# Shorter chains between engines in a two-layer attention kernel, and one conversion moved to VectorE

**Profile.** One profiled execution on the slowest core, in us unless ns is written; L12 is line 12 of the kernel. 1 busy time (PEld: TensorE's weight loads), 2 busy tenths in 40 slices (PEclk: granted clock), 3 DMA queues, 4 the chain that ended last, 5 costly groups with the idle time before them and its releaser, 6 DMA issues.

```text
span 256.2 us, 4635 instructions
## 1 busy us (share of the span) xinstructions
PE 238.8 (93%) x1707; PEld 151.1 (59%) x1707; DVE 179.4 (70%) x334; ACT 161.9 (63%) x271; POOL 74.4 (29%) x115
## 2 busy tenths in 40 slices
PE   5899999879988889989999999999999999999994
PEld 2577877534333456442564475267468777878883
DVE  0659888789997888989699998986932612324035
ACT  2167766697217978968986797798673666352420
POOL 4434788560003023200903900920640100000000
PEclk9999999999999999999999999999999999999999
DMA  7999791000000000000000000000000000200204
GB/s 213 346 383 228 179 307 64 0 3 0 3 1 0 0 0 3 0 0 4 3 0 0 3 0 4 0 3 0 0 4 0 0 0 0 84 0 6 79 0 164
DMA packets 11873, 13.32 MB, mean 52 GB/s; under 512 B 2789, under 2 KB 10853, under 8 KB 11621
## 3 DMA queue, kind: packets, MB, share of 16 engines
q1 hardware_dynamic: 11852, 13.05, 17.0%
HBM read 10.95 MB, written 2.10 MB: 51 GB/s over the span
## 4 chain that ended last, share of the span: by engine, by line
PE 57%; DVE 16%; issue 3%; POOL 2%; ACT 1%; DVEq 0%; POOLq 0%
PE ps L890 18%; DVE big L1640 6%; PE ps L975 5%; PE ps L720 5%; PE ps L765 5%; PE ps L798 4%; PE ps L829 4%; DVE big L1716 4%; PE ps L742 4%; PE ps L810 2%; PE ps L731 1%; PE ps L754 1%; PE ps L780 1%; PE ps L352 1%; PE ps L818 1%
## 5 line engine op out<-in xcount | busy, mean ns | idle before, releaser
L1716 DVE SCALAR_TENSOR_TENSOR big<-big,mask 128x1024 f32<-128x1024 f32 x40 | 49.6, 1298 | 0.0
L1214 ACT ACTIVATE big<-ps,shift_c 128x1024 f32<-128x1024 f32 x40 | 42.8, 1114 | 6.1 <-PE ps L765 5.1
L1198 ACT ACTIVATE big<-ps,b1e 128x512 fp8e4<-128x512 f32 x32 | 21.9, 687 | 27.6 <-PE ps L890 27.6
L1442 POOL TENSOR_TENSOR x_sb<-x_sb,borow 128x256 f32<-128x256 f32 x16 | 19.6, 1250 | 36.2 <-DVE big L1716 36.2
L890 PE MATMUL ps<-big_r,w1eh 128*128 128x512 f32 x96 | 26.6, 399 | 0.2 <-issue 0.2
L1830 DVE TENSOR_TENSOR big<-ps,big 128x256 f16<-128x256 f32 x16 | 6.8, 424 | 21.1 <-PE ps L975 20.3
L765 PE MATMUL ps<-r,kz 32*128 32x512 f32 x128 | 21.0, 640 | 0.0
L1640 DVE TENSOR_SCALAR_CACHE_REDUCE big<-ps,b1i 128x1024 f32<-128x1024 f32 (+1 forms) x17 | 19.6, 1219 | 0.5 <-PE ps L670 0.5
L890 PEld LDWEIGHTS ps<-big_r,w1eh 128*128 128x128 f32 x96 | 17.5, 188 | 4.2 <-issue 0.6
L670 PE MATMUL ps<-r 128*128 128x512 bf16 x64 | 16.0, 381 | 2.2 <-DVE big L1640 2.0
L332 POOL TENSOR_TENSOR nmean<-st,minus 128x4 f32<-128x4 f32 x12 | 3.4, 284 | 50.2 <-DVE st L319 50.2
(11 more groups left out here) (191 smaller groups left out, 465.1 us busy)
## 6 DMA issues: line engine op xcount, KB each, us to landing
x_sb<-x SPq DMA_DIRECT2D x4, 512.0 KB, 6.5
big<-w SPq DMA_DIRECT2D x2, 1024.0 KB, 10.2
out<-r SPq DMA_DIRECT2D x3, 512.0 KB, 3.0
big<-maskT SPq DMA_DIRECT2D x1, 1024.0 KB, 11.1
big<-w_1T SPq DMA_DIRECT2D x1, 1024.0 KB, 6.9
w1e_sb<-w_1T SPq DMA_DIRECT2D x1, 1024.0 KB, 8.0
big<-maskT SPq DMA_DIRECT2D x4, 208.0 KB
wq_sb<-wq1T SPq DMA_DIRECT2D x1, 512.0 KB
```

The lines of the kernel that those rows point to most:

```text
L1198: nc.scalar.activation(h8[:, blk % 2, m, :], ps[:, relu_bank(m, blk), :], ACT.Relu, bias=b1e[:, m:m + 1], saturate=False).then_inc(f_h8, 1)
L1214: nc.scalar.activation(es[:, u], ps[:, 2 * (u % 2):2 * (u % 2) + 2, :], ACT.Exp, scale=HD ** -0.5, bias=shift_c[:]).then_inc(t_exp, 1)
L1442: nc.gpsimd.tensor_tensor(x_sb[:, t, :], x_sb[:, t, :], borow[:], ALU.add).then_inc(x_bo, 1)
L1716: nc.vector.scalar_tensor_tensor(out=es[:, u], in0=es[:, u], scalar=CAP, in1=mask[:, 1 if u < 2 else 0, TB * blk:TB * (blk + 1)].unsqueeze ...
```

**Starting point.**

| what | value |
|---|---|
| median of 3 runs | 257.56 us |
| profiled execution, time | 258.15 us |
| profiled execution, span | 256.2 us |
| busy: TensorE / VectorE / ScalarE / GpSimd | 238.8 / 179.4 / 161.9 / 74.4 us |
| share of the last chain: TensorE / VectorE | 57% / 16% |
| eviction of the hidden layer (L1640) | 17 instructions, 19.6 us busy |

**Computes.**

```python
x = x + xattn0(layernorm(x), ctx)          # Q K^T softmax V, one head
x = x + ffn0(layernorm(x))                 # quantised, below
x = x + xattn1(layernorm(x), ctx, mask)    # 16 heads
x = x + ffn1(layernorm(x))

def quant_act_uint8(x):                    # one scale for the whole tensor
    s = max(max(x), EPS) / 255
    return clip(round(x / s), 0, 255) * s, s
def quant_linear(x, w, b):
    xq, s_in = quant_act_uint8(x)
    wq, s_w = quant_weight_int8_perchannel(w)
    return einsum('btd,fd->btf', xq, wq) + round(b / (s_in * s_w)) * s_in * s_w
def ffn0(x):
    h = relu(quant_linear(x, w1, b1))      # 256 -> 1024
    return quant_linear(h, w2, b2)         # 1024 -> 256
```

**Change tried.** It does five things. The keys of the first attention are copied out in two halves, and the next product takes the half of the contraction that is there. The turned input of blocks 0 and 1 goes to separate PSUM halves, ScalarE copies one half of each and VectorE the other. The rounding of the bias `b1i` moves from VectorE to GpSimd. Unit 0 of the hidden layer is evicted in two halves, one for each block, and the maximum over the units is scaled and reduced in two operations instead of three. Unit 1 of block 2 is converted by VectorE instead of ScalarE, between the ReLU of the second half of block 1 and the residual of block 0.

```diff
-DVE_INT = ((0, 1, 2), (0, 4), (0, 4), ())
+DVE_INT = ((0, 1, 2), (0, 4), (0, 1, 4), ())
...
+        def turned_input(blk, c):
+            k, at = (((0, 0), (1, 0)), ((5, 0), (3, 0)), ((0, 0), (0, 1)), ((5, 0), (5, 1)))[blk][c]
+            return ps[:, k, :].bitcast(BF16)[:, TB * at:TB * (at + 1)]
...
                 for k in range(DC):
                     last = mm(bank(1 + m, B * NK), wk0_sb[:, k, m * P:(m + 1) * P], ctx_sb[:, k, :],
                               start=(k == 0), stop=(k == DC - 1))
-            last.then_inc(p_k, 1)
+                last.then_inc(p_k, 1)
...
-            pe.wait_ge(p_ke, 1)
             pe.wait_ge(g_cent, 1)
-            for m in range(DC):
-                for k in range(DC):
+            for k in range(DC):
+                pe.wait_ge(p_ke, k + 1)
+                for m in range(DC):
                     last = mm(bank(4 + m, B * NK), wq0_sb[:, k, m * P:(m + 1) * P], k0T[:, k, :],
...
-            act.wait_ge(p_k, 1)
-            nc.scalar.copy(k0T, ps[:, 1:1 + DC, 0:B * NK]).then_inc(p_ke, 1)
+            for m in range(DC):
+                act.wait_ge(p_k, m + 1)
+                nc.scalar.copy(k0T[:, m, :], ps[:, 1 + m, 0:B * NK]).then_inc(p_ke, 1)
...
             for pair in range(NBLK // 2):
-                for h in range(1 if pair == 0 else 2):
+                for h in range(2):
                     blk = 2 * pair + h
                     act.wait_ge(b_T, blk + 1)
-                    nc.scalar.copy(xqT[:, :, TB * blk:TB * (blk + 1)],
-                                   ps[:, 5 * h, :].bitcast(BF16).rearrange("p (c t) -> p c t", c=DC)).then_inc(b_xqT, 1)
+                    if pair == 0:
+                        nc.scalar.copy(xqT[:, 0, TB * blk:TB * (blk + 1)], turned_input(blk, 0)).then_inc(b_xqT, 1)
+                    else:
...
             nc.gpsimd.tensor_scalar(s1w[:], sw1[:], sc[:, 2:3], None, ALU.mult).then_inc(w_unit, 1)
+            pool.wait_ge(w_bias, 3)
+            nc.gpsimd.tensor_scalar(b1i[:], b1i[:], sc[:, 3:4], RN, ALU.mult, ALU.add).then_inc(w_unit, 1)
+            pool.wait_ge(w_unit, 2)
+            nc.gpsimd.tensor_scalar(b1i[:], b1i[:], -RN, None, ALU.add).then_inc(w_unit, 1)
...
-            dve.wait_ge(b_T, 2)
-            nc.vector.tensor_copy(xqT[:, :, TB:2 * TB], ps[:, 5, :].bitcast(BF16).rearrange("p (c t) -> p c t", c=DC)
-                                  ).then_inc(b_xqTv, 1)
-
-            link(nc.vector.tensor_scalar(b1i[:], b1i[:], sc[:, 3:4], RN, ALU.mult, ALU.add))
-            link(nc.vector.tensor_scalar(b1i[:], b1i[:], -RN, None, ALU.add))
+            for blk in range(2):
+                dve.wait_ge(b_T, blk + 1)
+                nc.vector.tensor_copy(xqT[:, 1, TB * blk:TB * (blk + 1)], turned_input(blk, 1)).then_inc(b_xqTv, 1)
+
+            dve.wait_ge(w_unit, 3)
...
-            for u in range(2 * FC - 1):
+            hidden_max(0, 0, 1)
+            hidden_max(0, 1, 1)
+            for u in range(1, 2 * FC - 1):
                 hidden_max(u)
...
-            link(nc.vector.tensor_reduce(hm8[:], hmx[:], AX_X, ALU.max))
-            link(nc.vector.tensor_tensor(hm8[:], hm8[:], s1w[:], ALU.mult))
-            nc.vector.tensor_reduce(sc[:, 0:1], hm8[:], AX_X, ALU.max).then_inc(s_col, 1)
+            link(nc.vector.tensor_tensor(hm8[:], hmx[:], s1w[:].unsqueeze(2).broadcast_to((P, FC, 3)), ALU.mult))
+            nc.vector.tensor_reduce(sc[:, 0:1], hm8[:].rearrange("p m h -> p (m h)"), AX_X, ALU.max).then_inc(s_col, 1)
...
             quantised(1, 1)
+            hidden_int(2, 1)
             added(0)
```

More of the change, by code:

```diff
@@ L176, in layers_kernel @@
         s1w, b1i = sb("s1w", [P, FC]), sb("b1i", [P, FC])
-        hmx, hm8 = sb("hmx", [P, FC, 3]), sb("hm8", [P, FC])
+        hmx, hm8 = sb("hmx", [P, FC, 3]), sb("hm8", [P, FC, 3])
         sc2 = sb("sc2", [P, FC])
@@ L643, in input_turn @@
                 pe.wait_ge(b_xqa if blk // 2 else b_xq, blk % 2 + 1)
[L644 to L648, removed]
+                if blk > 1:
+                    pe.wait_ge(b_xqT, blk - 1)
                 for c in range(DC):
                     for j in range(TPB):
-                        last = nc.tensor.transpose(o[:, c, j * P:(j + 1) * P], xq[:, TPB * blk + j, c * P:(c + 1) * P],
-                                                   idb[:])
+                        last = nc.tensor.transpose(turned_input(blk, c)[:, j * P:(j + 1) * P],
+                                                   xq[:, TPB * blk + j, c * P:(c + 1) * P], idb[:])
                 last.then_inc(b_T, 1)
@@ L661, in first @@
                     elif u > 1:
-                        pe.wait_ge(b_h, u - 1 if u < 6 else u - 2)
+                        pe.wait_ge(b_h, u if u < 6 else u - 1)
                     for h in range(2):
+                        if m == 0:
+                            pe.wait_ge(b_xqT, 2 * pair + h + 1)
                         if m == 0 and pair == 0:
-                            pe.wait_ge(b_xqTv if h else b_xqT, 1)
-                        elif m == 0:
-                            pe.wait_ge(b_xqT, 2 + h)
+                            pe.wait_ge(b_xqTv, h + 1)
+                        if m == 1 and pair == 0 and h == 0:
+                            pe.wait_ge(b_xqTv, 2)
                         t = TB * (2 * pair + h)
@@ L671, in first @@
                                       start=(k == 0), stop=(k == DC - 1))
-                        if u == 2 * FC - 1 and h == 0:
+                        if u in (0, 2 * FC - 1) and h == 0:
                             last.then_inc(b_mm, 1)
@@ L691, in weight_turn @@
                 last.then_inc(w_T, 1)
-            pe.wait_ge(b_xqT, 3)
+            pe.wait_ge(b_xqT, 4)
             pe.wait_ge(w_q, 8)
@@ L704, in _ @@
             pe.wait_ge(w_ev, 3)
-            pe.wait_ge(b_h, 14)
+            pe.wait_ge(b_h, 15)
             warm(10)
@@ L1127, in _ @@
             for pair in range(NBLK // 2):
-                for h in range(1 if pair == 0 else 2):
+                for h in range(2):
                     blk = 2 * pair + h
                     act.wait_ge(b_T, blk + 1)
-                    nc.scalar.copy(xqT[:, :, TB * blk:TB * (blk + 1)],
-                                   ps[:, 5 * h, :].bitcast(BF16).rearrange("p (c t) -> p c t", c=DC)).then_inc(b_xqT, 1)
+                    if pair == 0:
+                        nc.scalar.copy(xqT[:, 0, TB * blk:TB * (blk + 1)], turned_input(blk, 0)).then_inc(b_xqT, 1)
+                    else:
+                        nc.scalar.copy(xqT[:, :, TB * blk:TB * (blk + 1)],
+                                       ps[:, 5 * h, :].bitcast(BF16).rearrange("p (c t) -> p c t", c=DC)).then_inc(b_xqT, 1)
                 if pair == 0:
@@ L1634, in hidden_max @@
                 pair, m = u // FC, u % FC
-                dve.wait_ge(b_mm, u + h + 1)
+                at = 2 if h else pair
+                dve.wait_ge(b_mm, u + h + 1 + (u > 0))
                 if u == 3:
@@ L1642, in hidden_max @@
                     ps[:, hidden_bank(u) + h:hidden_bank(u) + h + n, :].rearrange("p h t -> p (h t)"), b1i[:, m:m + 1],
-                    -1.0e38, ALU.add, ALU.max, accum_out=hmx[:, m, pair + h:pair + h + 1]).then_inc(b_h, 1)
-            for u in range(2 * FC - 1):
+                    -1.0e38, ALU.add, ALU.max, accum_out=hmx[:, m, at:at + 1]).then_inc(b_h, 1)
+            hidden_max(0, 0, 1)
+            hidden_max(0, 1, 1)
+            for u in range(1, 2 * FC - 1):
                 hidden_max(u)
@@ L1648, in _ @@
             hidden_max(2 * FC - 1, 1, 1)
-            dve.wait_ge(b_h, 2 * FC + 1)
-            dve.wait_ge(w_unit, 1)
-            link(nc.vector.tensor_reduce(hm8[:], hmx[:], AX_X, ALU.max))
-            link(nc.vector.tensor_tensor(hm8[:], hm8[:], s1w[:], ALU.mult))
-            nc.vector.tensor_reduce(sc[:, 0:1], hm8[:], AX_X, ALU.max).then_inc(s_col, 1)
+            dve.wait_ge(b_h, 2 * FC + 2)
+            link(nc.vector.tensor_tensor(hm8[:], hmx[:], s1w[:].unsqueeze(2).broadcast_to((P, FC, 3)), ALU.mult))
+            nc.vector.tensor_reduce(sc[:, 0:1], hm8[:].rearrange("p m h -> p (m h)"), AX_X, ALU.max).then_inc(s_col, 1)
             spread_max(2, 0, 4)
```

**Predicted.** The prediction took chains between engines as the bound, with no load waits between 12 and 51 us; 0.6 (start) + 0.8 (hidden layer) + 0.2 (maximum) = 1.6 us gave 255.9 us, range 255.2 to 256.9.

**Effect.** The edit hardly moved the run time (-0.44%).

The changed kernel took 257.19 us (median of 20 runs, 256.6 to 258.66). The kernel before, run beside it, took 258.25 us (20 runs, 257.44 to 259.48), 0.69 us more than in its first three runs. The ratio is 0.9956, with a 95% interval of 0.994 to 0.9972: about 1.14 us faster (0.0044 x 258.25), clear of noise. The profiled execution took 256.62 us with a span of 254.7 us, 1.5 us under the span of before.

What follows compares the result with a forecast made beforehand.

Steps and rivals of the forecast that it cites:

- the first hidden layer: Units 0 and 1: with bias on GpSimd and copies split, VectorE begins near 54.9 and 56.4 us; 0.8 us won.
- the closing maximum: Closing chain of the maximum: one of three operations, 0.19 us with its gap, falls away; 0.2 us won.
- the start: Keys' copy and next product in halves: 0.75 us, cut to 0.6 for VectorE reaching a weight load earlier.
- ScalarE's conversions of the input: Before unit 6: they start 0.6 us later, within the slack; delaying blocks 2, 3 and unit 6 was the slower risk.
- The conversion moved to VectorE: Block 2: the added 0.43 us fits VectorE's idle 0.72 us before block 0's residual; ScalarE's earlier end brings 0.

**Why the prediction was wrong in its size.**

The forecast was 1.6 us, and about 1.14 us came. The main cause of the measured 1.14 us is the first hidden layer: VectorE starts on its units 0.87 us sooner after the input's scale (5.88 instead of 6.75 us), and the closing maximum is 0.17 us shorter. With the start put back as it was, and all else changed, the kernel took 257.12 us, ratio 0.9959 (0.994 to 0.9978), which is 1.06 us (0.0041 x 258.49); the whole change has 0.9956.

- **The first hidden layer (bias on GpSimd, copies and unit 0 in halves), forecast 0.8 us: right.** The traces show 0.87 us in each of the three kernels with this part. The bias's move is not enough alone: with it as the only edit the stretch fell by 0.28 us, as VectorE then waited 0.83 us for TensorE's matmuls on both blocks. ScalarE's conversions of the input, which now start 0.49 us later after the scale, delayed nothing: unit 6 still waited 0.46 us for TensorE (before 0.47).
- **The closing maximum, two operations for three, forecast 0.2 us: right**, 0.17 us.
- **The conversion moved to VectorE, forecast 0: right by the traces.** The stretch from the hidden scale to the residual took 8.93 us before, after, and in the changed kernel with the conversion back on ScalarE. The times of that last kernel, 256.94 us over 6 runs against 257.19, are too few to tell them apart.
- **The start (the keys copied, and the next product ordered, by halves), forecast 0.6 us: this step failed.** The prediction said that nothing waits for a load between 12 and 51 us, so that time won early should mostly travel to the end, and it cut the 0.75 us by only 0.15 for a load reached earlier. The local gain was real: VectorE's first score maximum came at 13.09 us, against 13.85 with the old start and all else changed. But VectorE then stood idle for `b2c`, a bias and the last of the four loads that its first maximum over the weights waits for: 1.26 us in the changed kernel, 1.74 us with the start's halves as the only edit. By the scale of the input the 0.76 us were gone (49.72 us with the halves, 49.65 without). The kernel with these halves alone took 258.13 us, ratio 0.9989 (0.997 to 1.0007): 0.28 us instead of 0.6, although by the times alone 0.6 would still be inside. With the joint wait split, so that the first maximum needs only its own weights, the same halves brought 0.81 us (257.6 to 256.79 us; as an estimate from the single runs, 0.4 to 1.3). So the load took the gain. The step was not sure at its other end either: TensorE's 0.76 us of idle time fell away in two of the four traces with the halves, and in the other two it waited 0.32 and 1.29 us for VectorE's centring of the query weights.
- **Reading that no wait in one trace means slack.** In the trace of before VectorE reached this wait 0.5 us after the load had landed, near 19.25 us. That trace was the exception. Two other kernels with the old start waited there 0.44 and 0.17 us, and in the kernel before with the wait split the load landed 1.3 us after VectorE had come. Splitting the wait gave ratio 0.9965 (0.9943 to 0.9986), where nothing had been expected. In these four traces VectorE came at 18.7 to 19.7 us and the load at 19.2 to 20.7, so time won ahead of it was mostly time to wait.
- **The absolute time.** 257.19 us is above the range, whose top was 256.9. The forecast stood on a median of 257.56 us for the kernel before; beside the changed one it took 258.25. (257.56 - 1.6 is 255.96, which the prediction gave as 255.9.) As a ratio the forecast was 255.9 / 257.56 = 0.9936, just below the measured interval of 0.994 to 0.9972. The direction was right, the size of one term was not.

Why so small a load lands so late: in the trace of before `b2c` has 1.0 KB and took 8.0 us from issue to landing, `b1c`, the other bias, with 4.0 KB the same, while 308 KB at the head of the queue took 3.0 us. The small loads stand behind 2 MB of weights. In the Trainium skill, "DMA: Bandwidth & Descriptors", section "Queues, rings and completion order", each DMA engine consumes the descriptors of a ring in order. By that rule a small load behind large ones comes late, and the trace agrees (8.0 us against 3.0). VectorE first uses the two biases at 39.2 and 39.3 us there, so neither was needed at the wait.

About 0.1 us of the lead is lost between the residual and a VectorE operation at 131 to 133 us (45.89 us between them before, 45.98 after). The changed kernel with the conversion back on ScalarE has 46.00, and with the old start 46.01, so it is neither; its cause was not followed.

**What to carry to other kernels.**

Before counting on time won early, look for the next wait at which two arrivals meet, and read how far apart they are: a wait of zero in one trace may be half a microsecond of luck, and a joint wait for several loads is as late as the last of them. Wait for each operand alone, and issue small loads ahead of large ones where the order is free (the second was not tried here). Where a unit waits for two engines, shortening one of them uncovers the other: here the bias alone gave 0.28 us and, with the halves, 0.87.

**What the runs showed of the hardware that was not expected.**

The landing of the same small load moved from 19.18 to 20.11 us over the five traces in which VectorE waited for it, while the stretches from the scale of the input to the hidden scale repeated within 0.02 us among kernels of the same code. In each of the five it landed 8.1 to 8.2 us after its issue, and it was the issue that moved, from 10.99 to 12.04 us, with the time SyncE took over the loads ahead (for three loads of the input 2.14 us in the trace with 10.99, 3.20 us in that with 12.04). Among these traces, then, the arrival moved with SyncE's issuing. That it is a source of the scatter between the timed runs is likely and was not tried.

The last four stores took SyncE 2.59 us to issue in the traces of the kernel before and of the changed one, and 4.04 us in that of the kernel with only the bias moved, whose row stands second:

```profile
251.84 2.59 SPq L416 DMA_DIRECT2D out<-r  x4
...
251.05 4.04 SPq L416 DMA_DIRECT2D out<-r  x4
```

That trace's span, 256.9 us, is therefore longer than that of before (256.2 us), though VectorE began its last sum out of PSUM earlier (252.04 against 252.83 us). A span alone would have misled.

The two bias operations took VectorE 0.58 and 0.55 us on 128x8 elements, and GpSimd 0.39 and 0.25. Another 128x8 operation with a scale per partition took VectorE 0.23 us, at 78.23. GpSimd was busy with weights during the slow ones (from 53.61 us on, 2.37 us) and idle during the other; whether that is why was not tried.
